# Rope attention: two PSUM banks for turned probabilities, three for scores, q spread over three batches

## The chip, the cores and the metric

One core of a Trainium2 chip runs the whole kernel. The metric is the device time of one execution in microseconds (us), lower is better. The engines are TensorE (PE in the profile, its weight loads PEld), VectorE (DVE), ScalarE (ACT), GpSimd (POOL) and SyncE (SP). PSUM has eight banks of 128 x 512 fp32; this kernel names each of them.

## The reference

A two-layer decoder on x of shape (16, 128, 128), six sublayers, each followed by a layer norm of x plus its output. The stages are: causal attention, alignment by dynamic time warping, a mixture of experts, plain attention, rope cross-attention, and a recurrent cell. The change is in the last stage of the kernel, which holds the last two sublayers:

```python
# _L1_xattn_ref: 16 heads of 8
q = (query @ Wq.T + bq).reshape(B, Sq, NHEAD, HEAD_DIM)
k = (key @ Wk.T + bk).reshape(B, Sk, NHEAD, HEAD_DIM)
v = (value @ Wv.T + bv).reshape(B, Sk, NHEAD, HEAD_DIM)
q = q * cos + _rotate_half(q) * sin
k = k * cos + _rotate_half(k) * sin
scores = jnp.einsum('bqhd,bkhd->bhqk', q * scale, k)
attn = jax.nn.softmax(scores, axis=-1)
out = jnp.einsum('bhqk,bkhd->bqhd', attn, v).reshape(B, Sq, D_MODEL)
return out @ Wo.T + bo
...
# _L1_ffn_ref: a scan over the 16 batches, then one output
def step(c, xt):
    ft = jax.nn.sigmoid(xt @ wf.T + c @ uf.T + bf)
    it = jax.nn.sigmoid(xt @ wi.T + c @ ui.T + bi)
    gt = jnp.tanh(xt @ wc.T + c @ uc.T + bc)
    c = ft * c + it * gt
    return (c, None)
c_final, _ = lax.scan(step, c0, x)
h = jnp.tanh(jnp.einsum('tbi,oi->tbo', x, wo) + c_final @ uo.T + bo)
```

## The kernel before

The kernel runs its stages one after the other, with a barrier of all engines between them. Inside a stage each engine has its own queue, written out by hand as a loop over batches b and head groups g, and the queues meet only in semaphores. An engine works through its queue strictly in the order written.

`rope_stage` (from L1339) takes 16 batches of 128 rows. A batch has four groups of four heads (G = 4). For each group t = 4b + g the work is: scores of four heads at once (TensorE, L1471, K = 32 rows), their maximum (VectorE, L1613), exp with the sum (ScalarE, L1540), reciprocal and normalisation (VectorE, L1599 and L1602), four transposes into `ppt` (TensorE, L1512), the copy to `probT` (ScalarE L1570 for groups 0 to 2, VectorE L1641 for group 3) and the product with v into `po` (TensorE, L1503). When the fourth group of a batch is done, VectorE copies `po` to `oT` (L1608), and TensorE makes y (L1449), which VectorE adds to the residual (L1620). GpSimd normalises z into `x_all` and prepares k and v of the next batch.

Beside that run the "items" of TensorE, each of which takes one of two banks `pmm` in turn. They are listed by `items_of(b)`, in an early and a late place of every group: `xt` (four transposes of x), `qa` and `qb` (q and turned q of four batches at once, "a quad"), y, `rt` (transpose of the finished x), `ra` and `rb` (the recurrence's gates). An item waits until the tile of the item two places before it has been moved out.

In group g of batch b TensorE's queue has this order: at g = 0 and g = 2 the scores of the two groups two steps ahead, the early items, the product with v of the group before (at g = 0 that is group 3 of batch b - 1), the transposes of this group, the late items. Banks: `pmm` 2, `psc` 4 (one for each group), `ppt` 1, `po` 1. Scores of groups t+2 and t+3 wait for `prob_ready >= t`.

VectorE's order at g = 0 is: normalise, copy `oT`, maximum two groups ahead, and so on. A quad lies within one batch, b = -2, 2, 6, 10: `xt` early in group 0, `qa` late in group 1, `qb` early in group 3; VectorE moves `qa` at g = 2 and `qb` at g = 3, and adds them into `qT` at g = 0 of the next batch (L1646).

At the end, in batch index 16, `outputs(c)` (L1474 to L1484, one block for each 4 batches: a bias product L1477 and four products with `wo` L1483) is called after each group, the last one after the loop. Then come the closing products with the final state (L1523), tanh (L1574), sum with x, statistics, and the last normalisation. VectorE does the first half of all batches wholly, then the second.

`attention_stage`, used for causal and plain attention, ends on TensorE with eight products that nobody reads (L329).

Of the kernel before, what the change touches and what calls it, by code (L numbers as in the profile page):

```python
# [14 lines left out]
P = 128  # L15
NB = 16
# [72 lines left out]
def attention_stage(nc, kind, x_all, xin_all, consts, weights, meanwhile=None):  # L89
# [39 lines left out]
    with ExitStack() as ctx:  # L129
# [89 lines left out]
        with nc.Block() as block:  # L219
# [6 lines left out]
            def _(pe):  # L226
# [101 lines left out]
                for _ in range(8):  # L328
                    pe.matmul(psc[0][:, :], consts["ident"], consts["f32"][:, 0:SPAN], start=True, stop=True)  # L329
# [1010 lines left out]
def rope_stage(nc, x_all, consts, weights, recurrent, out):  # L1340
    G, dh = 4, 8
    LAST = NB + 3
    WIDE = 4 * 136

    def items_of(b):
        quad = (b + 2) // 4 if (b + 2) % 4 == 0 and 0 <= b + 2 < NB else None
        early, late = [[] for _ in range(4)], [[] for _ in range(4)]
        if quad is not None:
            early[0].append(("xt", quad))
        if 0 <= b - 1 < NB:  # L1350
            late[1].append(("y", b - 1))
# [12 lines left out]
    for b in range(-2, LAST):  # L1364
# [5 lines left out]
    with ExitStack() as ctx:  # L1370
# [26 lines left out]
        psc = [pb(f"psc{i}") for i in range(4)]  # L1397
        ppt, po = pb("ppt"), pb("po")
# [23 lines left out]
        with nc.Block() as block:  # L1422
# [8 lines left out]
            def _(pe):  # L1431
# [32 lines left out]
                def scores(b, g, t):  # L1464
# [3 lines left out]
                    wait(pe, prob_ready, t - 2)  # L1468
                    for u in range(2):
                        r = 32 * (g + u)  # L1470
                        pe.matmul(psc[g + u][:, :], qT[b // 4 % 2][r:r + 32, b % 4 * P:(b % 4 + 1) * P],  # L1471
                                  kT[b % 2][r:r + 32, :, :], start=True, stop=True).then_inc(scores_made, 1)

                def outputs(c):  # L1474
                    if c == 0:
                        pe.wait_ge(prob_ready, NB * G)
                    pe.matmul(psc[c][:, :], consts["ones"][0:1, :],  # L1477
                              recurrent["bo"][0:1, :].rearrange("p (o d) -> p o d", o=1)
                              .broadcast_to([1, 4, D]), start=True, stop=False, skip_group_check=True)
                    for m in range(4):  # L1480
                        b = 4 * c + m
                        pe.wait_ge(moved["rt"], b + 1)
                        pe.matmul(psc[c][:, m * D:(m + 1) * D], rT[:, b * P:(b + 1) * P],  # L1483
                                  recurrent["wo"], start=False, stop=False, skip_group_check=True)  # L1484

                for b in range(-2, LAST):
# [590 lines left out]
```

## Time and profile before

| | us |
|---|---|
| Median of 3 runs (1218.3 to 1219.96) | 1219.59 |
| The profiled execution | 1224.45 |
| Its span, first to last instruction | 1222.3 |
| PE busy | 974.4 (80%) |
| DVE busy | 740.0 (61%) |
| ACT busy | 701.2 (57%) |
| POOL busy | 353.4 (29%) |
| Mean granted TensorE clock | 0.902 |

Busy shares are means over six stages with different limits. The granted clock is TensorE's, as a share of 2.4 GHz; its other level, 0.5, is 1.2 GHz. In a timeline or a chain, "x4" is the number of instructions merged into one line, and an arrow in brackets names what ended an idle time. Records of TensorE overlap a little, so differences of start times are safer than durations.

### The profile page before, as it was taken

Reading aid. Unit: us, or ns where it says so; the run is one execution under the profiler, and the core shown is the slowest. Engines: PE = TensorE matmul, PEld = TensorE weight load, DVE = VectorE, ACT = ScalarE, POOL = GpSimd, SP = SyncE. Lnnn points to the kernel's source line nnn. Section 1 sums busy time; section 2 is a strip of 40 time slices with the busy share of each in tenths; the row PEclk is TensorE's granted clock in tenths of the full one; section 3 lists DMA queues with packets and bytes.
Section 4 is the critical chain, followed back from the end, with each engine's and each line's share of the span. In section 5 each row is a group of like instructions: output and inputs, shape, how many; then the busy total and the mean of one; then the engine's idle time right before and its main releaser. Section 6 shows DMA issues by size and latency. Waiting matters only on the chain. (4 is left out here: it accounts for less than half of the span.)

```text
span 1222.3 us, 25580 instructions
## 1 busy us (share of the span) xinstructions
PE 974.4 (80%) x7974; PEld 723.8 (59%) x7974; DVE 740.0 (61%) x1858; ACT 701.2 (57%) x2722; POOL 353.4 (29%) x789
## 2 busy tenths in 40 slices
PE   3999999998400045999995999999999977888885
PEld 2777777776200044777774777777777743445454
DVE  3554555453786677334344577777777744688873
ACT  3766766674500031111112899999999945788873
POOL 2123333321000019000000044544444451455451
PEclk9999999999755556999997899999999995899997
DMA  5500000000431210000000000000000000000000
GB/s 198 138 2 1 0 0 0 0 1 1 82 71 21 69 57 13 1 1 1 0 0 0 2 2 2 0 0 0 0 0 0 2 1 1 1 2 2 1 1 35
DMA packets 23843, 21.58 MB, mean 18 GB/s; under 512 B 5056, under 2 KB 21600, under 8 KB 23104
## 3 DMA queue, kind: packets, MB, share of 16 engines
q1 hardware_dynamic: 17728, 16.82, 5.2%
q10 hardware_dynamic: 6048, 3.95, 1.7%
q8 instruction: 33, 0.54, 0.2%
q14 instruction: 34, 0.28, 0.1%
HBM read 16.54 MB, written 4.22 MB: 17 GB/s over the span
## 5 line engine op out<-in xcount | busy, mean ns | idle before, releaser
L375 ACT ACTIVATE plain_prob<-plain_psc,plain_negmax 128x128 f32<-128x128 f32 x512 | 183.4, 397 | 0.0
L375 ACT ACTIVATION_READ_ACCUMULATOR plain_prob<-plain_psc,plain_negmax 128x1 f32 x512 | 122.1, 238 | 0.0
L1177 ACT ACTIVATE moe_act<-moe_a 128x512 f32<-128x512 f32 x48 | 28.7, 597 | 148.0 <-PE moe_g L1118 148.0
L413 DVE TENSOR_REDUCE plain_negmax<-plain_psc 128x4 f32<-128x512 f32 x128 | 87.7, 686 | 13.5 <-PE plain_psc L245 13.2
L1540 ACT ACTIVATE rope_prob<-rope_psc,rope_negmax 128x128 f32<-128x128 f32 x256 | 90.5, 378 | 9.0 <-DVE rope_negmax L1613 7.4
L405 DVE TENSOR_TENSOR plain_prob<-plain_prob,plain_share 128x512 f32<-128x512 f32 x128 | 91.1, 712 | 4.4
L375 ACT ACTIVATE causal_prob<-causal_psc,causal_negmax 128x128 f32<-128x128 f32 x256 | 91.1, 386 | 1.6 <-DVE causal_negmax L413 1.6
L387 ACT ACTIVATE plain_probT<-plain_ppt 128x512 f32<-128x512 f32 x128 | 78.6, 614 | 18.7 <-PE plain_ppt L321 18.5
L321 PE MATMUL plain_ppt<-const_f_sb,plain_prob 128*128 128x128 f32 x512 | 84.3, 287 | 0.2
L387 ACT ACTIVATE causal_probT<-causal_ppt 128x512 f32<-128x512 f32 x64 | 38.9, 607 | 64.5 <-PE causal_ppt L321 64.5
L267 PE MATMUL plain_pmm<-plain_xT,w_L_attn_w_qkv 128*128 128x128 f32 x512 | 73.4, 289 | 1.5 <-ACT plain_xT L339 1.5
L245 PE MATMUL plain_psc<-plain_kT,plain_qT 32*128 32x128 f32 x1024 | 74.5, 284 | 0.0
L413 DVE TENSOR_REDUCE causal_negmax<-causal_psc 128x4 f32<-128x512 f32 x64 | 43.9, 687 | 48.9 <-PE causal_psc L245 48.9
L267 PE MATMUL causal_pmm<-causal_xT,w_L_attn_w_qkv 128*128 128x128 f32 x512 | 69.0, 285 | 0.5 <-DVE causal_xT L348 0.5
L321 PEld LDWEIGHTS plain_ppt<-const_f_sb,plain_prob 128*128 128x128 f32 x512 | 53.9, 141 | 26.0 <-issue 19.8
L245 PEld LDWEIGHTS plain_psc<-plain_kT,plain_qT 32*128 32x128 f32 x1024 | 62.3, 187 | 10.7 <-issue 10.6
L267 PEld LDWEIGHTS plain_pmm<-plain_xT,w_L_attn_w_qkv 128*128 128x128 f32 x512 | 65.1, 199 | 5.9 <-ACT plain_xT L339 1.1
L1205 DVE SCALAR_TENSOR_TENSOR moe_z<-moe_down,moe_gate,moe_z 128x128 f32 (+1 forms) x112 | 32.2, 345 | 58.1 <-PE moe_down L1135 58.1
L267 PEld LDWEIGHTS causal_pmm<-causal_xT,w_L_attn_w_qkv 128*128 128x128 f32 x512 | 64.4, 198 | 4.3 <-DVE causal_xT L348 0.8
L1135 PE MATMUL moe_down<-proj_last,moe_h 64*128 64x128 f32 x256 | 62.1, 322 | 0.0
L1133 PE MATMUL moe_down<-proj_first,moe_h 128*128 128x128 f32 x256 | 61.0, 320 | 0.0
L944 ACT ACTIVATE dtw_away<-dtw_away 128x512 f32<-128x512 f32 x4 | 2.5, 630 | 100.1 <-DVE dtw_away L969 100.1
(360 smaller groups left out, 2477.5 us busy)
## 6 DMA issues: line engine op xcount, KB each, us to landing
w_L_ffn_c_fc<-in_L_ffn_c_fc_dram SPq DMA_DIRECT2D x1, 1536.0 KB, 10.9
w_L_attn_w_qkv<-in_L_attn_w_qkv_dram SPq DMA_DIRECT2D x1, 1536.0 KB, 6.5
x_all<-in_x_dram SPq DMA_DIRECT2D x4, 256.0 KB, 7.0
w_L_attn_w_qkv<-in_L_attn_w_qkv_dram SPq DMA_DIRECT2D x1, 1024.0 KB, 9.6
ctx_all<-in_ctx_dram SPq DMA_DIRECT2D x1, 1024.0 KB, 5.1
ctxT_all<-in_ctx_T_dram SPq DMA_DIRECT2D x1, 1024.0 KB, 7.0
dist_dram<-dtw_a SPq DMA_DIRECT2D x8, 128.0 KB, 2.5
out_dram<-x_all SPq DMA_DIRECT2D x4, 256.0 KB, 2.0
```

The source lines that it names most:

```text
L245: mm = pe.matmul(s[:, n * P:(n + 1) * P], qT[p][r:r + dh, c * P:(c + 1) * P], kT[p][r:r + dh, c * P:(c + 1) * P], start=not causal, stop=T ...
L267: mm = pe.matmul(m[:, n * P:(n + 1) * P], weights["wqkv"][:, first + n * P:first + (n + 1) * P], xT[p][:, :], start=True, stop=True)
L321: mm = pe.transpose(ppt[:, n * P:(n + 1) * P], prob[g % 2][:, n * P:(n + 1) * P], consts["ident"])
L375: ins = act.activation(prob[ge % 2][:, n * P:(n + 1) * P], psc[ge % 4][:, n * P:(n + 1) * P], ACT.Exp, bias=negmax[:, ge % 4, n:n + 1], ac ...
L387: act.activation(probT[g % 2][:, :], ppt[:, :], ACT.Copy)\
L405: dve.tensor_tensor(pr, pr, spread(share[:, g % 4, :], [P, 4, P]), op=ALU.mult)\
L413: dve.tensor_reduce(negmax[:, gm % 4, :], psc[gm % 4][:, :].rearrange("p (h k) -> p h k", h=4), AX.X, ALU.max, negate=True).then_inc(max_r ...
L1133: pe.matmul(down[e][:, cols], h[p][e][:, cols], first, start=True, stop=False)
L1135: mm = pe.matmul(down[e][:, cols], h[p][2][64 * e:64 * e + 64, cols], last, start=False, stop=True)
L1177: act.activation(act_a[u][:, :], up[u][0][:, :], ACT.Silu)\
L1205: dve.scalar_tensor_tensor(zb, down[e][:, m * D:(m + 1) * D], gate2[:, bass.ds(b * N_EXP + 2 * before + e, 1)], base, ALU.mult, ALU.add).t ...
L1540: ins = act.activation(prob[ge % 2][:, n * P:(n + 1) * P], psc[ge][:, n * P:(n + 1) * P], ACT.Exp, bias=negmax[:, ge, n:n + 1], accum_out= ...
```

## The change

The stage gets two banks for turned probabilities (`ppt0`, `ppt1`) and three for scores. Scores of groups t+2 and t+3 now take banks (t+2) % 3 and (t+3) % 3 and wait for `prob_ready >= t + 1`. In TensorE's queue a group's transposes come ahead of the product with v of the group before, and wait for the copy of two groups before, not of the last. The loop starts at b = -4. The x transposes of a quad stand early in group 1 of b = 0, 4, 8 (and -4), `qa` late in group 3 of the same batch, `qb` late in group 3 of the next one. VectorE moves `qa` at g = 0 of b = 1, 5, 9, `qb` at g = 0 one batch later, and adds them as before at g = 0 of b = 3, 7, 11. Products that nobody reads: 4 in place of 8 at the end of the causal stage, 11 in place of 8 at the end of the plain one, 1 at b = -4 and 3 at b = -2 in the rope stage. At the end two output blocks follow batch index 16, the third follows the loop, and the fourth stands between the second and the third closing product. VectorE's order at the end alternates between the halves.

```diff
@@ attention_stage
-                for _ in range(8):
+                for _ in range({"causal": 4, "plain": 11}[kind]):
                     pe.matmul(psc[0][:, :], consts["ident"], consts["f32"][:, 0:SPAN], start=True, stop=True)
@@ rope_stage
-    LAST = NB + 3
+    FIRST_BODY, LAST = -4, NB + 3
...
-        quad = (b + 2) // 4 if (b + 2) % 4 == 0 and 0 <= b + 2 < NB else None
+
+        quad = (b + 4) // 4 if b % 4 == 0 and b + 4 < NB else None
+        late_quad = (b + 3) // 4 if b % 4 == 1 and b + 3 < NB else None
         early, late = [[] for _ in range(4)], [[] for _ in range(4)]
         if quad is not None:
-            early[0].append(("xt", quad))
+            early[1].append(("xt", quad))
         if 0 <= b - 1 < NB:
             late[1].append(("y", b - 1))
-        if quad is not None:
-            late[1].append(("qa", quad))
         if 0 <= b - 2 < NB:
             early[2].append(("rt", b - 2))
             late[2].append(("ra", b - 2))
+            late[3].append(("rb", b - 2))
         if quad is not None:
-            early[3].append(("qb", quad))
-        if 0 <= b - 2 < NB:
-            late[3].append(("rb", b - 2))
+            late[3].append(("qa", quad))
+        if late_quad is not None:
+            late[3].append(("qb", late_quad))
         return early, late
...
-        psc = [pb(f"psc{i}") for i in range(4)]
-        ppt, po = pb("ppt"), pb("po")
+        psc = [pb(f"psc{i}") for i in range(3)]
+        ppt, po = [pb("ppt0"), pb("ppt1")], pb("po")
+        ends = psc + ppt[1:]
...
-                    wait(pe, prob_ready, t - 2)
+                    wait(pe, prob_ready, t - 1)
...
+                def keep_busy(times):
+                    for _ in range(times):
+                        pe.matmul(psc[0][:, :], consts["ident"], consts["f32"][:, 0:SPAN], start=True, stop=True)
+
-                for b in range(-2, LAST):
+                for b in range(FIRST_BODY, LAST):
                     early, late = items_of(b)
+                    if b == -2:
+                        keep_busy(3)
                     for g in range(G):
+                        if b == -4 and g == 3:
+                            keep_busy(1)
...
                         for k, i in early[g]:
                             item(k, i)
+                        if 0 <= b < NB:
+                            pe.wait_ge(norm_ready, t + 1)
+                            wait(pe, probT_ready, t - 1)
+                            for n in range(4):
+                                mm = pe.transpose(ppt[g % 2][:, n * P:(n + 1) * P], prob[g % 2][:, n * P:(n + 1) * P],
+                                                  consts["ident"])
+                            mm.then_inc(prob_turned, 1)
                         bv, gv = b - (g == 0), (g - 1) % G
...
-                        if 0 <= b < NB:
-                            pe.wait_ge(norm_ready, t + 1)
-                            wait(pe, probT_ready, t)
-                            for n in range(4):
-                                mm = pe.transpose(ppt[:, n * P:(n + 1) * P], prob[g % 2][:, n * P:(n + 1) * P],
-                                                  consts["ident"])
-                            mm.then_inc(prob_turned, 1)
                         for k, i in late[g]:
                             item(k, i)
-                        if b == NB and g < 3:
-                            outputs(g)
-                outputs(3)
+                    if b == NB:
+                        outputs(0)
+                        outputs(1)
+                outputs(2)
                 pe.wait_ge(c_ready, NB + 1)
                 for c in range(4):
+                    if c == 2:
+                        outputs(3)
...
-                        if g == 0 and quad is not None:
+                        if g == 1 and quad is not None:
                             act.wait_ge(made["xt"], quad + 1)
...
-                        if quad is not None and g in (2, 3):
-                            k, n = (("qa", 0), ("qb", 1))[g - 2]
+                        if g == 0 and b % 4 in (1, 2) and b - b % 4 + 4 < NB:
+                            n, quad = b % 4 - 1, b // 4 + 1
+                            k = ("qa", "qb")[n]
...
+                sums(0)
+                stats(0)
+                sums(2)
+                stats(1)
+                combine(0)
+                stats(2)
+                refine(0)
+                stats(3)
+                combine(1)
+                refine(1)
```

## Rows read from the trace of the kernel before

**Rows 1.** Windows, steady rope stage: us, each engine's busy us (instructions), clock, DMA.
```profile
1100.00:1150.00 50.00, 41.86 (x363) 24.79 (x355) 43.32 (x104) 41.07 (x191) 23.50 (x50) 1.00 0.01 1
```

**Rows 2.** Timeline, groups 3 and 0: start us, us, engine, line, operation, [idle before].
```profile
1115.57 0.69 DVE L1602 TENSOR_TENSOR rope_prob<-rope_prob,rope_share 128x512 f32<-128x512 f32 x1
...
1116.28 0.42 PE L1503 MATMUL rope_po<-rope_probT,rope_v 128*32 128x128 f32 x8
...
1116.64 0.66 PE L1512 MATMUL rope_ppt<-const_f_sb,rope_prob 128*128 128x128 f32 x4
...
1116.95 0.65 ACT L1563 ACTIVATE rope_gates<-rope_pmm,columns 128x128 f32<-128x128 f32 x2
...
1117.33 0.69 DVE L1641 COPY rope_probT<-rope_ppt 128x512 f32<-128x512 f32 x1 [0.37 <-PE rope_ppt L1512]
...
1117.67 1.13 PE L1471 MATMUL rope_psc<-rope_kT,rope_qT 32*128 32x512 f32 x4
...
1118.14 0.69 DVE L1602 TENSOR_TENSOR rope_prob<-rope_prob,rope_share 128x512 f32<-128x512 f32 x1
...
1118.73 0.43 PE L1503 MATMUL rope_po<-rope_probT,rope_v 128*32 128x128 f32 x8
...
1119.22 0.29 DVE L1608 COPY rope_oT<-rope_po 128x128 f32<-128x128 f32 x1 [0.39 <-PE rope_po L1503]
```

**Rows 3.** Waits, 1052 to 1186 us: us in total, times, longest us.
```profile
DVE rope_oT L1608 <- PE rope_po L1503: 6.7, 13, 1.0
...
DVE rope_probT L1641 <- PE rope_ppt L1512: 4.3, 13, 0.4
```

**Rows 4.** Chain of waits, scores of the rope stage: start us, us, what.
```profile
1022.94 2.01 PE rope_psc L1471 x4
...
1062.23 1.06 PE rope_psc L1471 x4
...
1117.74 1.06 PE rope_psc L1471 x4
...
1127.29 1.06 PE rope_psc L1471 x4
...
1140.15 1.06 PE rope_psc L1471 x4
```

**Rows 5.** Windows of 2 us in which the granted clock changes.
```profile
1016.00:1018.00 2.00, 0.10 (x4) 0.00 (x0) 1.29 (x2) 1.15 (x7) 1.04 (x1) 0.67 0.00 0
...
1050.00:1052.00 2.00, 1.90 (x5) 0.30 (x4) 0.07 (x1) 0.73 (x5) 0.00 (x0) 0.80 0.00 0
...
1190.00:1192.00 2.00, 2.00 (x7) 1.07 (x7) 0.77 (x3) 0.00 (x0) 0.86 (x3) 0.69 0.00 0
```

**Rows 6.** Timeline, end of the causal stage and the first product after it.
```profile
285.56 7.03 PE L329 MATMUL causal_psc<-const_f_sb 128*128 128x512 f32 x16
...
289.54 0.40 POOL L463 TENSOR_TENSOR x_all<-causal_zt,causal_rs 128x128 f32<-128x128 f32 x1
...
293.54 0.63 PE L612 MATMUL dtw_turn<-const_f_sb,x_all 128*128 128x128 f32 x4 [0.95 <-PEq L36]
```

**Rows 7.** Timeline, GpSimd's last step of the plain stage, TensorE's first after.
```profile
1005.89 0.40 POOL L463 TENSOR_TENSOR x_all<-plain_zt,plain_rs 128x128 f32<-128x128 f32 x1
...
1007.62 1.09 PE L1441 MATMUL rope_pmm<-const_f_sb,x_all 128*128 128x128 f32 x4 [4.16 <-PEq L36]
```

**Rows 8.** Chain of waits, first q and first scores of the rope stage.
```profile
1009.53 3.80 PE rope_pmm L1446 x4
...
1014.96 1.18 PE rope_psc L1471 x8
```

**Rows 9.** Chain of waits, the end: first output block, y, closing products.
```profile
1187.65 1.05 PE rope_psc L1477 x2
...
1189.79 0.22 PE rope_pmm L1449 x2
...
1205.95 1.80 PE rope_psc L1523 x16
```

More of the change, by code:

```diff
@@ L1476, in outputs @@
                         pe.wait_ge(prob_ready, NB * G)
-                    pe.matmul(psc[c][:, :], consts["ones"][0:1, :],
+                        pe.wait_ge(probT_ready, NB * G)
+                    pe.matmul(ends[c][:, :], consts["ones"][0:1, :],
                               recurrent["bo"][0:1, :].rearrange("p (o d) -> p o d", o=1)
@@ L1482, in outputs @@
                         pe.wait_ge(moved["rt"], b + 1)
-                        pe.matmul(psc[c][:, m * D:(m + 1) * D], rT[:, b * P:(b + 1) * P],
+                        pe.matmul(ends[c][:, m * D:(m + 1) * D], rT[:, b * P:(b + 1) * P],
                                   recurrent["wo"], start=False, stop=False, skip_group_check=True)
-                for b in range(-2, LAST):
+                def keep_busy(times):
+                    for _ in range(times):
+                        pe.matmul(psc[0][:, :], consts["ident"], consts["f32"][:, 0:SPAN], start=True, stop=True)
+                for b in range(FIRST_BODY, LAST):
                     early, late = items_of(b)
+                    if b == -2:
+                        keep_busy(3)
                     for g in range(G):
+                        if b == -4 and g == 3:
+                            keep_busy(1)
                         t = b * G + g
@@ L1507, in _ @@
                             mm.then_inc(pv_made, 1)
-                        if 0 <= b < NB:
-                            pe.wait_ge(norm_ready, t + 1)
-                            wait(pe, probT_ready, t)
-                            for n in range(4):
-                                mm = pe.transpose(ppt[:, n * P:(n + 1) * P], prob[g % 2][:, n * P:(n + 1) * P],
-                                                  consts["ident"])
-                            mm.then_inc(prob_turned, 1)
                         for k, i in late[g]:
                             item(k, i)
-                        if b == NB and g < 3:
-                            outputs(g)
-                outputs(3)
+                    if b == NB:
+                        outputs(0)
+                        outputs(1)
+                outputs(2)
                 pe.wait_ge(c_ready, NB + 1)
                 for c in range(4):
+                    if c == 2:
+                        outputs(3)
                     for m in range(4):
-                        mm = pe.matmul(psc[c][:, m * D:(m + 1) * D], c_state[0][:, :], recurrent["uo"],
+                        mm = pe.matmul(ends[c][:, m * D:(m + 1) * D], c_state[0][:, :], recurrent["uo"],
                                        start=False, stop=True, skip_group_check=True)
@@ L1529, in _ @@
                 act.preload_act_table(ACT.Exp)
-                for b in range(-2, LAST):
-                    quad = (b + 2) // 4 if (b + 2) % 4 == 0 and 0 <= b + 2 < NB else None
+                for b in range(FIRST_BODY, LAST):
+                    quad = (b + 4) // 4 if b % 4 == 0 and b + 4 < NB else None
                     for g in range(G):
@@ L1569, in _ @@
                             wait(act, probT_ready, t)
-                            act.activation(probT[g % 2][:, :], ppt[:, :], ACT.Copy).then_inc(probT_ready, 1)
+                            act.activation(probT[g % 2][:, :], ppt[g % 2][:, :], ACT.Copy).then_inc(probT_ready, 1)
                 for c in range(4):
                     act.wait_ge(sums_made, c + 1)
-                    act.activation(chunk(last_z, c), psc[c][:, :], ACT.Tanh).then_inc(tanh_ready, 1)
+                    act.activation(chunk(last_z, c), ends[c][:, :], ACT.Tanh).then_inc(tanh_ready, 1)
                 act.preload_act_table(ACT.Abs_reciprocal_sqrt)
@@ L1592, in _ @@
                    .then_inc(c_ready, 1)
-                for b in range(-2, LAST):
+                for b in range(FIRST_BODY, LAST):
                     for g in range(G):
@@ L1612, in _ @@
                             wait(dve, prob_ready, t - 1)
-                            dve.tensor_reduce(negmax[:, gm, :], psc[gm][:, :].rearrange("p (h k) -> p h k", h=4),
+                            dve.tensor_reduce(negmax[:, gm, :], psc[(t + 2) % 3][:, :].rearrange("p (h k) -> p h k", h=4),
                                               AX.X, ALU.max, negate=True).then_inc(max_ready, 1)
-                        quad = (b + 2) // 4 if (b + 2) % 4 == 0 and 0 <= b + 2 < NB else None
                         if g == 2 and 0 <= b - 1 < NB:
@@ L1674, in stats, with combine, refine @@
                         dve.bn_stats(last_st[:, b, :], last_z[:, b * D:(b + 1) * D]).then_inc(last_stats, 1)
-                for h in range(2):
-                    bs = slice(8 * h, 8 * h + 8)
-                    sums(2 * h)
-                    stats(2 * h)
-                    stats(2 * h + 1)
+                def combine(h):
                     for b in range(8 * h, 8 * h + 8):
-                        dve.wait_ge(last_stats, 8 * h + b % 8 + 1)
+                        dve.wait_ge(last_stats, b + 1)
                         dve.bn_aggr(last_mv[:, b, :], last_st[:, b, :]).then_inc(last_aggr, 1)
                     dve.wait_ge(last_aggr, 8 * h + 8)
+                    bs = slice(8 * h, 8 * h + 8)
                     link(dve.tensor_scalar(var[:, bs], last_mv[:, bs, 1], 1e-5, None, ALU.add))
+                def refine(h):
+                    bs = slice(8 * h, 8 * h + 8)
                     dve.wait_ge(rough_ready, h + 1)
```

6 lines of the change are left out of this document (3 added, 3 removed).

## The prediction

> **What bounds the kernel now.** I read the windows by stage first. The stage that the change rewrites, the rope stage, begins at 1007.6 us and ends the span at 1222.3. In its steady part TensorE is busy 84% of the time, VectorE 87%, ScalarE 82% [rows 1]: no engine is full, so the order of the work on them sets the pace. The second view is the timeline of one batch [rows 2]. VectorE is the engine with the fewest holes. It stands idle twice in a batch: 0.37 us ahead of its copy of the fourth group's turned probabilities (L1641, it waits for the transposes), and 0.39 us ahead of the copy of the output sum, `oT` (L1608, it waits for the product with v). The waits of the whole steady part say the same, 13 times each [rows 3]. The third view is the chain of waits: the scores of group 2 come every 9.55 us, and 12.86 us apart where q for four more batches is made in between [rows 4]. So q costs 3.31 us, three times in the stage (a fourth, the first, stands ahead of the loop). The fourth view is the granted clock: 0.5 from 1016.7 to 1050.8 us, after a start in which TensorE had almost nothing to do, and again from 1190.8 on [rows 5] (a clock of 0.67 over 2 us is 0.68 us at 1 and the rest at 0.5). Between the chain's scores at 1022.94 and those at 1062.23 lie three batches and one q: 39.29 us, where three full-clock batches and a q are 3 x 9.55 + 3.31 = 31.96. The low clock costs 7.3 us there, some 2.5 us for each batch.
>
> **The sum** is made against the profiled execution (span 1222.3, 1224.45 us in all) and carried over as a difference to the median of the runs, 1219.59. A difference of 0.2%, 2.4 us, is about what a measurement can tell from none.
>
> **Causal keep-busy products, 8 to 4.** They run to 292.59 us, and the barrier lets TensorE go at 293.54, while GpSimd's last step had ended at 289.94 [rows 6]. With four they end near 289.1, and GpSimd is last. In the plain stage, where GpSimd is last, TensorE starts 1007.62 - 1006.29 = 1.33 us after it [rows 7]. So 289.94 + 1.33 = 291.27: 2.3 us gained. The bound on the other side is a clock that falls in the pause of 2.2 us now left; the distance products that follow take about 10 us of TensorE, and some of them at half speed would give the gain back (0 to -2.3). I take -2.3.
>
> **Plain keep-busy products, 8 to 11.** At 0.86 us each (7.03/8, rows 6) they end near 1005.9 if they start as now, under GpSimd's 1006.29 [rows 7]: nothing. Were GpSimd 0.4 us faster they would show. What they buy is a pause of 1.7 instead of 4.2 us ahead of the rope stage, so the clock should still be high there.
>
> **First q.** The two q products take 3.80 us at the low clock [rows 8]; at the high one about 1.8. The one new keep-busy product lies under ScalarE's table load and copy. Scores would then be ready to go 2.0 us earlier, but the three keep-busy products (2.6 us) stand in the queue ahead of them, and VectorE's two evictions and its addition cover only some 1.6 of that. So -2.0 + 1.0 = -1.0; were the clock low, the three would take 5.2 and the sum would be up to +3. I take -1.1, the scores at 1013.85 instead of 1014.96.
>
> **Transposes ahead of the product with v.** TensorE runs its queue in order, so what moves ahead delays what it passes. At group 3, the transposes now follow group 2's product with v (0.36 us, 1116.28 to 1116.64, rows 2); they were late by that, and the change gives it back: VectorE's 0.37 us goes. At group 0 it is the other way round. VectorE needs the last product with v of the batch before for `oT`, straight after the normalisation. That product stands now directly behind the scores (1117.67 to 1118.73). After the change there come first the group 2 product (0.36), which then still has to be done, then the scores, then the transposes of group 0 (0.6), which themselves wait for the normalisation that VectorE has only just ended (1118.83). So `oT` starts 0.36 + 0.6 = 0.96 us later, and all of VectorE's queue behind it: the maximum of group 2, for which ScalarE's exp waits, the next normalisation and everything up to the addition of y. Less 0.36 this is **0.6 us more for each batch**. The lower bound, if the scores also started earlier by what is regained, is 0.25; the upper is the whole 0.96. Of 15 such places about 14 are at the high clock: +8.4 (3.5 to 13).
>
> **Two banks, three banks.** The second bank for turned probabilities takes away a wait for a copy that in rows 2 was long done. Three banks for scores make scores wait for one exp more. In rows 2 ScalarE had left the exp of the group in hand for the gates at 1116.95, before the scores start at 1117.67, so I price it at 0 in the steady part; at the ramp up to one pair of scores (1.06 us) goes behind an exp, 0 to +1.
>
> **q spread over three batches.** The x transposes move to group 1, where TensorE waits for the normalisation: free. The two products stand behind the recurrence products and right ahead of the scores that group 0 needs: 2 x 0.9. VectorE still does three instructions of 0.7. Nothing covers either, as the path runs through both: 3.9 against 3.31 now, +0.5 each, +1.5 in three (-3 to +2).
>
> **The low clock.** The scores (32 rows) and the products with v (32 columns), with four transposes a group, ran from 1018 to 1050 without lifting the clock; it came back only when a q product stood beside transposes and y [rows 5, 8]. After the keep-busy products TensorE again has only scores to do until the first exp and normalisation are through, over 3 us, so I expect the fall again. The q products now come in batch 0 and batch 1. If the clock comes back with the first the loss is 2.5 + 0.9, if with the second 6.8; the middle, 5.1, is 2.2 less than now. Beside this the Trainium skill ("TensorE: Matmul & The Clock Gate", Part 4) holds that a transpose does not count as TensorE being busy for the clock. By that rule the transposes moved next to the q products would not help, and the late return below would be the case; the rows can't settle it, since dense products stood beside the transposes each time.
>
> **The end.** The first output block (1187.65 to 1189.79, 2.14 us) goes behind y of the last batch, and the last such block behind the first two closing products [rows 9]. At the high clock that takes 2 x 2.14 = 4.3 us off the path to the first tanh, and the later third tanh, for which VectorE now waits ahead of its statistics, gives 2.1 back. With the clock low during the three blocks, as now from 1190.8, it is +2. I take -2.1.
>
> **Sum:** -2.3 - 1.1 + 8.4 + 1.5 - 2.2 - 2.1 = +2.2. 1224.45 becomes 1226.7, and the median 1219.59 becomes **1221.8**.
>
> **Rivals.**
> - *Clock held or regained at once* (0.26): the keep-busy products, and transposes that no longer pause, keep the clock up through batch 0, and the end runs at the high clock. Then 5.1 of the low clock's cost and 2.2 of the end go too: 2.2 - 5.1 - 2.2 = -5.1, 1214.5. For it: 11 products and a short pause. Against: the empty stretch in the ramp stays.
> - *No loss per batch* (0.12): VectorE reaches `oT` later anyway, so that the product with v is ready. It needs another wait at group 0 that the trace doesn't show. +2.2 - 8.4 = -6.2, 1213.4.
> - *Clock back only in batch 3 or later* (0.20): slower. It decides from the point where neither q product stands close enough to other full-size products; then batches 2 and 3 run low as well, with the recurrence's products in them at half speed, 3 us each: 1221.8 + 6 = 1227.8.
> - The forecast's own case has 0.36 and holds from 1217.5 to 1226. What is left (0.06) is a clock that changes in the middle stages since they start 2.3 us earlier.
>
> **Range and chances.** 1211 to 1230 leaves out the ends of both outer cases. Faster than 1217.2: 0.38 from two rivals and 0.02 from the rest, 0.40. Between 1217.2 and 1222.0: 0.19 of the forecast's case and 0.04 of the rest, 0.23. Slower: the late return's 0.20 and 0.17 of the forecast's case, 0.37.
>
> **What would show it.** Right: TensorE after the causal stage 2.3 us earlier; scores of group 2 about 10.1 us apart in a batch without q; idle ahead of `oT` near 1.3 us and none ahead of the fourth copy; q at 3.5 to 4 us; granted clock 0.5 from about 1014 on for one or two batches. Wrong: a distance of 9.5 or less (no loss per batch), a clock of 1.0 through batches 0 and 1, or one still low in batch 3.

## The result, and the profile after

| | before | after |
|---|---|---|
| Median of the runs, us | 1219.08 (1218.3 to 1219.96, 4 runs) | 1263.85 (1260.9 to 1266.73, 4 runs) |
| The profiled execution, its span | 1224.45, 1222.3 | 1261.91, 1259.8 |
| Mean granted TensorE clock | 0.902 | 0.879 |

The change makes the kernel 3.8% slower (ratio 1.0381, 95% interval 1.035 to 1.0412; 44.8 us between the medians), where the prediction had 2.2 us and a range up to 1230. Where the runs of one kernel fall into a faster and a slower group, as those of q_spread_alone below do, its ratio is made from the faster ones. The page of the changed kernel: its span, the clock in 40 slices of 31.5 us, and the group of the transposes.

```profile
span 1259.8 us, 25561 instructions
...
PEclk9999999998655567999987999999999976777878
...
L1510 PE MATMUL rope_ppt<-const_f_sb,rope_prob 128*128 128x128 f32 x256 | 53.5, 346 | 34.1 <-DVE rope_prob L1616 34.1
```

The last eight digits are the rope stage. Before the change it had one low stretch at its start and two at its end (from 1190.8 to 1201 us and from 1214.8 us on); now the clock is between 0.6 and 0.8 of full nearly all the way. The transposes now wait 34.1 us in total for the normalised probabilities. The stage in one window, after (us, PE, PEld, DVE, ACT, POOL busy with counts, clock, DMA):

```profile
1013.50:1225.00 211.50, 175.07 (x1110) 99.02 (x1111) 128.66 (x315) 136.91 (x617) 67.94 (x162) 0.76 0.00 1
```

and before:

```profile
1015.00:1187.00 172.00, 143.35 (x1124) 80.84 (x1124) 135.39 (x316) 133.77 (x619) 73.34 (x161) 0.90 0.01 1
```

VectorE and ScalarE are busy about as long in both (128.66 and 135.39, 136.91 and 133.77 us). TensorE has about as many instructions (1110 and 1124) and takes 175.07 us for them instead of 143.35, at a lower clock. A clock of 0.76 is the level 0.5 for 48% of 211.5 us, 101 us; 0.90 is 20% of 172 us, 34 us. In windows of 1 us from 1013 to 1180 the clock falls from 1.0 to 0.5 ten times after the change, and once before it.

**One batch at full clock** shows what the new order does by itself. The chain of waits of the changed kernel (start us, us, what), scores of batch 1's group 0, then group 2 of batches 8, 9, 12, 13 and 15:

```profile
1022.35 1.35 PE rope_psc L1473 x4
...
1126.60 1.06 PE rope_psc L1473 x4
...
1137.53 1.06 PE rope_psc L1473 x4
...
1180.39 1.06 PE rope_psc L1473 x4
...
1190.46 1.06 PE rope_psc L1473 x4
...
1215.28 1.05 PE rope_psc L1473 x3
```

1180.39 to 1190.46 is 10.07 us, where before it was 9.55 [rows 4]; 1126.60 to 1137.53, with one of q's two pairs of products in it, is 10.93. The last scores of the kernel before, in its own chain:

```profile
1178.18 1.06 PE rope_psc L1471 x4
```

The timeline of the changed kernel over the turn from one batch to the next (columns as in rows 2):

```profile
1190.32 0.69 DVE L1616 TENSOR_TENSOR rope_prob<-rope_prob,rope_share 128x512 f32<-128x512 f32 x1
...
1190.39 1.13 PE L1473 MATMUL rope_psc<-rope_kT,rope_qT 32*128 32x512 f32 x4
...
1191.45 0.66 PE L1510 MATMUL rope_ppt<-const_f_sb,rope_prob 128*128 128x128 f32 x4
...
1192.04 0.43 PE L1521 MATMUL rope_po<-rope_probT,rope_v 128*32 128x128 f32 x8
...
1192.53 0.29 DVE L1622 COPY rope_oT<-rope_po 128x128 f32<-128x128 f32 x1 [1.53 <-PE rope_po L1521]
...
1193.54 1.09 DVE L1616 TENSOR_TENSOR rope_prob<-rope_prob,rope_share 128x512 f32<-128x512 f32 x1
...
1194.69 0.66 PE L1510 MATMUL rope_ppt<-const_f_sb,rope_prob 128*128 128x128 f32 x4 [2.23 <-DVE rope_prob L1616]
...
1195.28 0.43 PE L1521 MATMUL rope_po<-rope_probT,rope_v 128*32 128x128 f32 x8
```

TensorE has the scores, group 0's transposes and only then the product with v, so VectorE stands 1.53 us ahead of `oT` (0.39 before, [rows 2]). Its queue behind that, a maximum and the next normalisation, is late by as much, and the transposes of group 1 wait for that normalisation: TensorE stands still for 2.23 us in one piece. In the batch ahead the same hole is 1.82 us, and no fall of the clock follows it. Over the whole stage such a hole stands in each batch from batch 1 on, 1.23 to 2.48 us long. Before the change TensorE's idle time came in smaller pieces, with the product with v between them. Its timeline from the scores to the next scores:

```profile
1118.73 0.43 PE L1503 MATMUL rope_po<-rope_probT,rope_v 128*32 128x128 f32 x8
...
1119.08 0.66 PE L1512 MATMUL rope_ppt<-const_f_sb,rope_prob 128*128 128x128 f32 x4
...
1120.52 0.42 PE L1503 MATMUL rope_po<-rope_probT,rope_v 128*32 128x128 f32 x8 [0.78 <-ACT rope_probT L1570]
...
1120.97 0.66 PE L1512 MATMUL rope_ppt<-const_f_sb,rope_prob 128*128 128x128 f32 x4
...
1122.28 1.13 PE L1471 MATMUL rope_psc<-rope_kT,rope_qT 32*128 32x512 f32 x4 [0.42 <-issue]
```

0.78 and 0.42 us. Right behind the hole in the changed kernel, the clock goes; windows of 2 us of it:

```profile
1192.00:1194.00 2.00, 0.47 (x10) 0.16 (x8) 1.43 (x4) 1.14 (x4) 1.92 (x3) 1.00 0.00 0
1194.00:1196.00 2.00, 1.31 (x14) 0.87 (x14) 1.97 (x6) 1.58 (x8) 1.20 (x3) 1.00 0.00 0
1196.00:1198.00 2.00, 2.00 (x10) 1.02 (x9) 1.37 (x4) 1.59 (x9) 0.00 (x0) 0.72 0.02 4
1198.00:1200.00 2.00, 2.00 (x15) 1.28 (x14) 1.93 (x7) 1.43 (x7) 0.00 (x0) 0.50 0.02 4
```

TensorE has 0.47 us of work in the first of them, and from about 1196.9 on it runs at 0.5 (a clock of 0.72 over 2 us is 0.88 us at 1). The waits from 1052 to 1215 us (us in total, times, longest us):

```profile
PE rope_ppt L1510 <- DVE rope_prob L1616: 25.5, 12, 2.5
DVE rope_oT L1622 <- PE rope_po L1521: 23.1, 12, 2.7
...
DVE rope_probT L1655 <- PE rope_ppt L1510: 19.0, 11, 2.0
```

`oT` waits 23.1 us where it was 6.7 [rows 3], the fourth copy 19.0 where it was 4.3 [rows 3]: at the low clock the transposes are late again for VectorE, which in the full-clock batch they are not.

**Where the 37.5 us between the two spans are.** Three stretches, from starts in the chains:

| stretch | before | after | more |
|---|---|---|---|
| start to group 0 scores of batch 1 | 1022.94 | 1022.35 | -0.6 |
| from there to group 2 scores of batch 15 | 155.24 | 192.93 | +37.7 |
| from there to the end | 44.12 | 44.52 | +0.4 |

The middle one holds 14.5 batches. At full clock it would be 14.5 x 9.55 + 3 x 3.31 = 148.4 us before, which leaves 6.8 to the low clock. After, the order makes it 14.5 x 10.07 = 146.0, and six pairs of q products 6 x 0.86 = 5.2. VectorE's part of q (three instructions of 0.7 us, three times) follows in the next batch, where no stretch at full clock shows its price; it is 0 to 6.3. So the low clock takes 35.5 to 41.8 us after the change: **29 to 35 of the 37.7 us are the clock**, 7.5 are the order at full clock (14.5 x 0.52), and q lies between -4.8 and +1.5. In the middle stretch the clock was low for about 29 us before and 93 us after. A microsecond of low clock thus cost 0.24 us before and 0.38 to 0.45 after.

### The profile page after: what moved, and what is told of

Read it like the earlier page. It is cut to its first block and busy times, and to the rows that moved or that the text cites. A ratio compares the mean times of both kernels' runs of the same rounds, so it can differ in the third digit from the quotient of the medians.

```text
span 1259.8 us, 25561 instructions
## 1 busy us (share of the span) xinstructions
PE 1005.6 (80%) x7949; PEld 742.7 (59%) x7980; DVE 733.0 (58%) x1858; ACT 705.9 (56%) x2722; POOL 348.5 (28%) x789
## 5 line engine op out<-in xcount | busy, mean ns | idle before, releaser
L1510 PE MATMUL rope_ppt<-const_f_sb,rope_prob 128*128 128x128 f32 x256 | 53.5, 346 | 34.1 <-DVE rope_prob L1616 34.1
L1510 PEld LDWEIGHTS rope_ppt<-const_f_sb,rope_prob 128*128 128x128 f32 x256 | 38.5, 178 | 55.7 <-DVE rope_prob L1616 47.4
```

What stands on the lines that cost most here:

```text
L1510: mm = pe.transpose(ppt[g % 2][:, n * P:(n + 1) * P], prob[g % 2][:, n * P:(n + 1) * P], consts["ident"])
```

## The experiments

The claim to test: the new order of TensorE's queue opens a hole ahead of group 1's transposes, and the loss is the clock that falls behind it. The rivals: it is the queue alone (VectorE late for `oT`); it is the banks, the q steps or the end; the clock falls for another reason. The kernel before ran beside each set (medians 1219.12, 1217.91 and 1217.11 us); ratios are to it.

### Which part

**order_alone**: the kernel before, with the banks and the moved transposes and nothing else.

```diff
@@ kernel before, with the new banks, TensorE's queue
+                        if 0 <= b < NB:
+                            pe.wait_ge(norm_ready, t + 1)
+                            wait(pe, probT_ready, t - 1)
+                            ... (four transposes into ppt[g % 2])
                         bv, gv = b - (g == 0), (g - 1) % G
                         ... (product with v)
-                        if 0 <= b < NB:
-                            ... (the same wait and transposes)
```

> The kernel before with the two and three banks and the transposes ahead of the product with v, and nothing else of the change. Theory Q (the order makes VectorE wait for the output sum at group 0, that leaves TensorE a hole ahead of the transposes of group 1, and in the hole the clock falls, batch after batch): most of the loss, 1245 to 1265 us, mean granted clock near 0.88, VectorE idle ahead of its copy to oT 20 us or more in total. Rival S (the spread of q or the new start and end are what loses): within 8 us of 1219.

Measured: 1263.43 us (1262.43 to 1269.54), ratio 1.0381 (1.0346 to 1.0416). The rope stage in one window:

```profile
1015.00:1225.00 210.00, 173.38 (x1088) 96.90 (x1088) 127.47 (x312) 136.24 (x611) 68.07 (x155) 0.74 0.00 1
```

The whole loss is there, and the clock with it. The other parts of the change are not needed for it.

**banks_alone**: the same without the moved transposes, so the two and three banks by themselves.

```diff
-        psc = [pb(f"psc{i}") for i in range(4)]
-        ppt, po = pb("ppt"), pb("po")
+        psc = [pb(f"psc{i}") for i in range(3)]
+        ppt, po = [pb("ppt0"), pb("ppt1")], pb("po")
...
-                    wait(pe, prob_ready, t - 2)
+                    wait(pe, prob_ready, t - 1)
...
-                            wait(pe, probT_ready, t)
+                            wait(pe, probT_ready, t - 1)
```

> The kernel before with two banks for turned probabilities and three for scores, order untouched. Theory Q: 1216 to 1223 us, as no wait on these banks shows in steady batches. Rival B (scores that wait for one exp more open the hole): 1240 us or more.

Measured: 1216.96 us (1215.5 to 1228.56), ratio 1.0006 (0.9974 to 1.0037). The banks cost nothing.

**product_first_at_g0**: the changed kernel, with the product with v ahead of the transposes in group 0 only.

```diff
-                        turn()
-                        product()
+                        if g == 0:
+                            product()
+                            turn()
+                        else:
+                            turn()
+                            product()
```

> The changed kernel, but at group 0 alone the product with v of the batch before goes ahead of the transposes again. Theory Q: VectorE's wait ahead of the copy to oT falls from over 1.5 us to 0.5 to 0.9 us, the clock stays at 1 after the start, 1210 to 1225 us. Rivals S and B: the loss stays, 1250 us or more.

Measured: 1245.37 us (1240.01 to 1248.61), ratio 1.0202 (1.0166 to 1.0239). That lies between the two ranges, so neither theory had it. Its waits from 1052 to 1200 us:

```profile
PE rope_ppt L1512 <- DVE rope_prob L1627: 19.3, 12, 2.2
...
DVE rope_oT L1633 <- PE rope_po L1525: 15.4, 12, 2.2
```

The hole ahead of the transposes is still up to 2.2 us, and VectorE still waits 15.4 us for `oT`. The reason, read from the order and these waits: with the old order at group 0 only, group 1's transposes still stand ahead of the product of group 0, so nothing is left to do between them and group 0's; and the product of group 2, which now stands behind group 3's transposes, still delays the scores. Undoing one of four places is not undoing the order.

**all_but_order**: the changed kernel with the product first in all four groups.

```diff
-                        turn()
-                        product()
+                        product()
+                        turn()
```

> The changed kernel with the product with v ahead of the transposes in every group, as before; banks, spread of q, keep-busy products and end stay changed. Theory Q: the loss is the order's, so 1205 to 1222 us, and what the other parts bring stands alone: the prediction's terms -2.3, -1.1, -2.2, -2.1 and +1.5 sum to -6.2, that is about 1213. Rival S (the spread of q costs much by itself): 1230 us or more.

Measured: 1223.18 us (1218.81 to 1229.53), ratio 1.0046 (1.0014 to 1.0078). So the order is worth some 41 us of the 45. The other parts together are not the gain of 6 that I expected, but a small loss. A window of it behind VectorE's addition of q in batch 3, and one of the later batches:

```profile
1048.00:1056.00 8.00, 7.37 (x43) 4.68 (x39) 5.97 (x16) 4.84 (x24) 3.13 (x6) 0.57 0.00 0
1130.00:1185.00 55.00, 46.03 (x410) 27.81 (x408) 48.57 (x118) 46.91 (x218) 27.27 (x60) 1.00 0.01 1
```

Behind the start its clock falls five times, from 1048 to 1120 us, and each fall comes 1.4 to 3.2 us behind the start of one of VectorE's nine q steps in batches 1 to 11. Behind the other four it stays up.

### The queue or the clock

**filled_hole**: the changed kernel, with work in the hole that nobody reads. It adds TensorE work, 2 products in each batch, 27.5 us in all at 0.86 each.

```diff
                         if 0 <= b < NB:
+                            if g == 1:
+                                wait(pe, probT_ready, t - 1)
+                                for _ in range(2):
+                                    pe.matmul(ppt[1][:, :], consts["ident"], consts["f32"][:, 0:SPAN],
+                                              start=True, stop=True)
                             pe.wait_ge(norm_ready, t + 1)
```

> The changed kernel with two more products that nobody reads, into the bank that the transposes of group 1 will write, ahead of them in every batch (work added, no wait taken away). Theory Q with the clock as the larger part: the hole is filled, the clock holds at 1 after the start, a batch takes 10.1 to 10.5 us and the kernel 1222 to 1240 us, faster than the change although it does more. If the queue order alone cost the time and the clock only followed: 1260 us or more.

Measured: 1224.95 us (1220.2 to 1227.84), ratio 1.0051 (1.0034 to 1.0068). Its window from 1018 to 1190 us:

```profile
1018.00:1190.00 172.00, 160.44 (x1179) 84.85 (x1177) 128.90 (x309) 130.84 (x593) 69.94 (x161) 1.00 0.01 1
```

VectorE waits for `oT` as it did (22.5 us in 13 times from 1052 to 1190), the order is that of the change, and 39 us are gone: the clock is 1.00 for 172 us. A batch takes 10.48 us in its chain (1158.68 to 1169.16), since the two products take more time than the hole left idle.

**order_with_ot_later**: the opposite. The queue's price is taken away, and TensorE's order is left: the changed kernel, with VectorE's copy to `oT` behind the maximum.

```diff
-                        if g == 0 and 0 <= b - 1 < NB:
-                            ... (wait for the product with v, copy to oT)
                         bm, gm = b + (g + 2) // G, (g + 2) % G
                         ... (maximum two groups ahead)
+                        if g == 0 and 0 <= b - 1 < NB:
+                            ... (the same)
```

> The changed kernel, with VectorE's copy to oT moved behind the maximum of two groups ahead, so that VectorE does 0.6 us of other work while TensorE finishes the product. Nothing changes in TensorE's order. Theory Q, cause in VectorE's wait: the wait shrinks by at least 0.6 us a batch, the normalisation of group 1 comes earlier, the hole on TensorE shrinks from about 2.2 to about 1.2 us and the clock stays up: 1205 to 1230 us. If the order of the transposes hurts by itself, whatever VectorE waits for: 1250 us or more.

Measured: 1242.39 us (1240.59 to 1243.59), ratio 1.0187 (1.0147 to 1.0227), between the two ranges again. Scores of one group in two neighbouring batches, from its chain, then the timeline at a hole of batch 11 and at one of batch 13, then the windows:

```profile
1175.48 1.06 PE rope_psc L1473 x4
...
1184.95 1.06 PE rope_psc L1473 x4
```

```profile
1155.04 0.68 DVE L1660 TENSOR_TENSOR rope_qT<-rope_qr 128x512 f32<-128x512 f32 x1
...
1156.64 0.66 PE L1510 MATMUL rope_ppt<-const_f_sb,rope_prob 128*128 128x128 f32 x4 [1.87 <-DVE rope_prob L1616]
...
1178.70 0.66 PE L1510 MATMUL rope_ppt<-const_f_sb,rope_prob 128*128 128x128 f32 x4 [1.22 <-DVE rope_prob L1616]
```

```profile
1013.00:1215.00 202.00, 172.75 (x1161) 98.70 (x1160) 134.98 (x326) 136.74 (x623) 73.74 (x171) 0.81 0.00 1
1154.00:1156.00 2.00, 0.76 (x12) 0.33 (x10) 1.68 (x5) 1.56 (x8) 1.70 (x3) 1.00 0.00 0
...
1158.00:1160.00 2.00, 2.00 (x6) 0.50 (x6) 0.69 (x1) 1.32 (x8) 0.00 (x0) 0.53 0.00 0
...
1165.00:1205.00 40.00, 33.62 (x303) 20.00 (x295) 33.27 (x84) 32.55 (x149) 19.89 (x44) 1.00 0.00 1
```

A batch at full clock is 9.47 us, shorter than the 9.55 of the kernel before, so in such a batch the queue costs nothing any more. There the hole has shrunk as expected: it is 1.22 to 1.41 us in the last four batches, and the clock is 1.00 through them. In the nine batches in which VectorE also has a q step between the maximum and the normalisation (L1660 above, or its move of q, L1646), the hole is 1.87 to 2.14 us, and the clock falls behind every one of the nine. The kernel is 24 us slower than the one before. What is left is the clock, and here the q steps have a part in it: each makes the hole longer by some 0.65 us (1.87 against 1.22).

**order_ot_later_one_fill**: that kernel with one unread product in the hole, where filled_hole had two.

```diff
+                            if g == 1:
+                                wait(pe, probT_ready, t - 1)
+                                pe.matmul(ppt[1][:, :], consts["ident"], consts["f32"][:, 0:SPAN],
+                                          start=True, stop=True)
```

> The changed kernel with the copy to oT later and one product that nobody reads ahead of the transposes of group 1 in every batch. Theory Q with the clock as the lever: a batch at the high clock took 9.47 us with the copy later, and the one filler holds the clock: 1202 to 1218 us, some 45 us below the change with TensorE's order untouched. If one filler is too little: the clock still falls, 1225 us or more.

Measured: 1215.96 us (1206.9 to 1222.14), ratio 0.999 (0.9949 to 1.0031).

```profile
1008.00:1180.00 172.00, 156.88 (x1130) 82.95 (x1128) 134.76 (x313) 131.51 (x609) 72.69 (x159) 0.96 0.01 1
```

The batch is still 9.48 us (1146.81 to 1156.29 in its chain). TensorE's work has grown by 0.86 us a batch, and the time has fallen by 26 us, because the clock is 0.96 where it was 0.81. So with the copy to `oT` later, TensorE's new order costs nothing as long as the clock holds, and what costs is the clock behind the hole.

### The other parts

**before_with_ot_later**: the kernel before with the later copy to `oT` alone (the edit of order_with_ot_later).

> The kernel before with the same move of the copy to oT and nothing else. Theory Q: the 0.39 us that VectorE idles there go, 16 times: 1211 to 1217 us. Rival (another wait takes its place, or y and the recurrence come too late): 1219 us or more.

Measured: 1214.49 us (1204.16 to 1215.87), ratio 0.9969 (0.9947 to 0.9991), as expected. A full-clock batch is 9.16 us (1144.00 to 1153.16 in its chain): VectorE's 0.39 us ahead of `oT` was on the path.

**q_spread_alone**: the kernel before with the three-batch q.

```diff
-            early[0].append(("xt", quad))
+            early[1].append(("xt", quad))
...
-            late[1].append(("qa", quad))
-            early[3].append(("qb", quad))
+            late[3].append(("qa", quad))
+        if late_quad is not None:
+            late[3].append(("qb", late_quad))
```

> The kernel before with q spread over three batches (and the loop from -4), nothing else. Theory W (the changed q leaves TensorE no dense stretch of two q products, so the clock, once it has fallen at the start, comes back later, and q itself costs what it did): 1219 to 1235 us, with a low clock past 1051 us. Rival (q spread is a gain that another part spoils): 1217 us or less.

Measured: median 1218.02 us, but its ten runs stand in two groups, 1201.6 to 1208.6 and 1215.9 to 1225.0. The mean clock of the runs goes with them, 0.912 to 0.921 in the first and 0.899 to 0.907 in the second. The ratio 0.9879 (0.984 to 0.9919) leaves out the five longest runs; by the medians the edit changes nothing. So this is inconclusive. The profiled execution (1215.87) has five falls of the clock from 1011 to 1180 us where the kernel before has one.

**end_alone**: the kernel before with the blocks and VectorE's order at the end of the change.

```diff
-                        if b == NB and g < 3:
-                            outputs(g)
-                outputs(3)
+                    if b == NB:
+                        outputs(0)
+                        outputs(1)
+                outputs(2)
...
+                    if c == 2:
+                        outputs(3)
```

> The kernel before with the reordered end alone. The prediction's term was -2.1 us, with ends at -4.3 and +2: 1214 to 1221 us. If the third tanh, for which VectorE now waits ahead of its statistics, eats the gain: 1219 us and the last scaling on ScalarE starts no earlier than in the kernel before after the first tanh plus 6.0 us.

Measured: 1217.0 us (1211.52 to 1226.79), ratio 0.9984 (0.9952 to 1.0016): no difference that can be told from none.

**parts_put_together**: all_but_order with the later `oT`, two unread products ahead of the first scores of batch 0 and one ahead of each group's transposes in batches 0 and 1.

```diff
+                        if b == 0 and g == 0:
+                            for _ in range(2):
+                                pe.matmul(ppt[1][:, :], consts["ident"], ...)
...
+                            if b in (0, 1):
+                                wait(pe, probT_ready, t - 1)
+                                pe.matmul(ppt[g % 2][:, :], consts["ident"], ...)
```

> All parts but the order, the copy to oT later, and products that nobody reads in batches 0 and 1 (one a group, two ahead of the first scores) to hold the clock through the start. If the low clock at the start costs the 7 us that were read: 1198 to 1210 us. If the added products cost as much as the clock gives: 1210 to 1220 us.

Measured: 1209.45 us (1207.22 to 1215.11), ratio 0.9929 (0.9901 to 0.9956). This version beats both kernels, by 0.7% and by 54 us.

```profile
1013.00:1175.00 162.00, 141.80 (x1153) 80.29 (x1152) 134.80 (x317) 132.63 (x619) 71.86 (x162) 1.00 0.01 1
```

**old_q_and_end_filled**: the same idea with the old q steps and the old end. The unread products are twelve instead of ten, and some stand elsewhere: two at b = -1, three ahead of the first transposes, one ahead of each of the other seven.

```diff
+                        if b == -1 and g == 0:
+                            ... (two unread products)
...
+                            if b in (0, 1):
+                                for _ in range(3 if t == 0 else 1):
+                                    pe.matmul(ppt[g % 2][:, :], consts["ident"], ...)
```

> The kernel before with the banks, the copy to oT later, the changed keep-busy products between stages, and fillers ahead of the first scores and in batches 0 and 1; old order, old q, old end. If the low clock at the start (7.3 us) and the idle at oT (0.39 us a batch) are what can be had, 1200 to 1208 us; if the fillers stand in the way, 1209 us or more.

Measured: 1214.61 us (1206.93 to 1217.72), ratio 0.998 (0.9946 to 1.0014). That is in the second range and not in the one I hoped for, though its clock is 0.97 from 1013 to 1180 us. The version with the spread q is 5.2 us faster; but the two kernels differ in the end and in the unread products too, so this doesn't prove that q does it.

## Why the prediction was wrong

The forecast had the sign of its likeliest case and a twentieth of the size. **The step that failed** is the sum of the transposes ahead of the product with v: "Of 15 such places about 14 are at the high clock: +8.4". It followed VectorE's 0.96 us to "the next normalisation", and stopped there. It never asked what TensorE does meanwhile, nor took the low clock for anything but a matter of the stage's start and end. The rows held what was needed for the question: a clock that stayed at 0.5 from 1016.7 to 1050.8 with TensorE at these very instructions [rows 5], and a price of 2.5 us for each low batch. What was not in them is how the clock goes when TensorE stands idle once in every batch; the runs showed it, with holes of 1.23 to 2.48 us, ten falls in 167 us and 29 to 35 us lost.

Point by point:

- **Causal keep-busy, -2.3**: right where it was to be seen, and worth less further on. The lines (timeline of the changed kernel) that answer rows 6:

```profile
285.17 3.60 PE L329 MATMUL causal_psc<-const_f_sb 128*128 128x512 f32 x8
...
289.16 0.40 POOL L463 TENSOR_TENSOR x_all<-causal_zt,causal_rs 128x128 f32<-128x128 f32 x1
...
290.74 1.50 PE L612 MATMUL dtw_turn<-const_f_sb,x_all 128*128 128x128 f32 x12 [1.96 <-PEq L36]
```

  TensorE starts 293.54 - 290.74 = 2.8 us earlier, of which 0.4 is GpSimd's own earlier end, 289.54 against 289.16. The clock held through the pause. But the rope stage starts only 0.65 us earlier (1006.97 against 1007.62): stages between gave back the rest.
- **Plain keep-busy, 0, and first q, -1.1**: right. From 1007.62 to the first scores at 1014.96 [rows 7, 8] it was 7.34 us, now 1006.97 to 1013.44, 6.47 us: -0.9. The q products run at the high clock.
- **Transposes ahead, 0.6 a batch**: right at full clock (9.55 to 10.07, +0.52, and 10.1 predicted; 1.53 us ahead of `oT`, and 1.86 in the batch ahead, where 1.3 was predicted). As 14.5 x 0.52 it is 7.5 us. Its consequence for the clock, 29 to 35 us, is the failed step.
- **Two banks, three banks, 0**: right (1.0006).
- **q spread, +1.5**: not decided. The term for TensorE was right, 10.93 - 10.07 = 0.86 us for a pair of products where 0.9 was predicted. Whether VectorE's three instructions are on the path too, the trace can't tell, so it is -4.8 to +1.5, and q_spread_alone scatters too much. What the term left out is that each of VectorE's steps stands between the maximum and the normalisation and makes TensorE's hole longer (order_with_ot_later).
- **Low clock at the start, -2.2**: the fall came (at 1016, 1014 predicted), and the return at 1022.8, earlier than predicted and without a q product. But after the first hole, 2.48 us in batch 1, it fell again at 1033.0, and stayed low to 1056.9. I had asked only when the clock comes back, not whether it stays.
- **The end, -2.1**: missed. It is +0.4 in the table above, and end_alone shows no difference either. Part of it runs at the low clock (0.80 from 1225 to 1240 us), the case that I had given +2.

**The rivals.** "Clock held or regained at once" and "No loss per batch" fell. "Clock back only in batch 3 or later", the slower one, was the nearest: the clock was low again from batch 1 to batch 3. But it took this for the end of the matter, two more low batches at 3 us each. The mechanism is a clock that falls anew in nearly every batch: 35.5 to 41.8 us over 14.5 batches is 2.4 to 2.9 for each, with the clock low for about half of the time.

**Transposes and the clock.** The prediction held that the transposes would not lift the clock without the q products. The timeline of the changed kernel ahead of the rise at 1022.8 us:

```profile
1018.82 1.11 PE L1510 MATMUL rope_ppt<-const_f_sb,rope_prob 128*128 128x128 f32 x4
...
1019.72 1.06 PE L1443 MATMUL rope_pmm<-const_f_sb,x_all 128*128 128x128 f32 x4
...
1020.65 1.12 PE L1510 MATMUL rope_ppt<-const_f_sb,rope_prob 128*128 128x128 f32 x4
...
1021.69 0.66 PE L1521 MATMUL rope_po<-rope_probT,rope_v 128*32 128x128 f32 x8
...
1022.28 1.36 PE L1473 MATMUL rope_psc<-rope_kT,rope_qT 32*128 32x512 f32 x4
```

Twelve transposes in a row, then the product with v and scores, and no dense product. The Trainium skill ("TensorE: Matmul & The Clock Gate", Part 4) holds that a transpose does not count as TensorE being busy in the same way; this one rise speaks against that rule here. The later rises, from 1065 to 1125 us, come beside or right behind the recurrence's full products and can't tell. The same page ("A second HAM failure mode: psum-queue depth-cycling") tells of a kernel whose TensorE stands idle for very short times between groups of products, so often that the clock goes up and down; this trace agrees, with ten falls in 167 us among idle times of 1.23 to 2.48 us.

**What stays open.** The parts without the order came to +5 us (all_but_order) where the terms above (-0.6 at the start, -4.8 to +1.5 for q, about 0 for the end) give at most 1. Low stretches behind VectorE's q steps stand in its trace, but whether they are the whole cause isn't settled, as the runs of q_spread_alone scatter by 23 us. Why product_first_at_g0 keeps so much of the loss was read from its waits, not tested. Whether it is the length of the hole or the little work around it that brings the clock down was not taken apart either: both the filling with one product and with two changed the two together. The length alone does not decide it: in the changed kernel the clock fell behind a hole of 1.23 us (at 1075) and not behind one of 1.82 (at 1184).

## What to carry to other kernels

Price a reordering twice: first what it delays at full clock, then whether it collects an in-order engine's idle time into one piece. TensorE's idle time was 1.2 us a batch in two pieces before, and 1.2 to 2.5 us in one piece after; 0.5 us of path a batch came with 2.4 to 2.9 us lost to the low clock. When the granted clock of a stage has ever been low in the trace of before, ask of every new hole there what the clock will do, and test it by putting an unread product into the hole: here 0.86 us of added work in each batch took 26 us away.

## What the runs showed of the hardware

- The clock falls on a busy TensorE. In the stretch from 1013.5 to 1225 us it was busy 83% of the time (175.07 of 211.5) and at 0.5 for almost half of it.
- Added work made kernels faster by 39 us (filled_hole) and 26 us (order_ot_later_one_fill). In these two kernels the hole cost more than the products put into it.
- Transposes follow the clock. Four of them at a clock of 0.5, then the product behind them (timeline of the changed kernel):

```profile
1107.78 1.06 PE L1510 MATMUL rope_ppt<-const_f_sb,rope_prob 128*128 128x128 f32 x4
...
1108.77 0.66 PE L1521 MATMUL rope_po<-rope_probT,rope_v 128*32 128x128 f32 x8
```

  0.99 us from start to start, and 0.59 at full clock (1191.45 to 1192.04 above). The scores take 2.01 and 1.06 us.
- The same kernel without any change ran from 1206.8 to 1225.6 us in one set of 31 runs, while the four runs of the changed one lie within 6 us. Single runs of this kernel can't show a difference of a few us.
